# Summing expert results with accumulating DMA instead of gathering them at the end

**Profile.** One profiled execution on the slowest core, in us unless ns is written; L12 is line 12 of the kernel. 1 busy time (PEld: TensorE's weight loads), 2 busy tenths in 40 slices (PEclk: granted clock), 3 DMA queues, 4 the chain that ended last, 5 costly groups with the idle time before them and its releaser, 6 DMA issues.

```text
span 772.5 us, 11825 instructions
## 1 busy us (share of the span) xinstructions
PE 591.7 (77%) x2966; PEld 405.3 (52%) x2982; DVE 418.2 (54%) x878; ACT 263.2 (34%) x493; POOL 175.7 (23%) x209
## 2 busy tenths in 40 slices
PE   3688889898668777588865443898888969997694
PEld 3555555554345554356532332676666747776231
DVE  3565676756337888857874753443443436322143
ACT  3143433434213444413442003343443546332000
POOL 0022333323212333301555250000000000000772
PEclk9777999999786979998787866899999999999699
DMA  6010100000003200710112185325536444332673
GB/s 225 13 52 16 30 25 5 15 17 15 16 1 123 97 14 14 249 77 1 55 55 110 64 317 191 136 83 178 175 94 230 163 165 163 109 97 80 180 236 129
DMA packets 31907, 77.49 MB, mean 100 GB/s; under 512 B 5506, under 2 KB 7172, under 8 KB 30212
## 3 DMA queue, kind: packets, MB, share of 16 engines
q1 hardware_dynamic: 25028, 41.46, 15.8%
q0 software_dynamic: 6848, 35.66, 13.5%
HBM read 47.74 MB, written 29.10 MB: 99 GB/s over the span
## 4 chain that ended last, share of the span: by engine, by line
PE 47%; DVE 12%; issue 11%; DMA 10%; POOL 8%; SPq 5%; ACT 5%; ACTq 1%; DVEq 0%; POOLq 0%
PE pair L458 7%; PE pair L459 6%; PE pair L460 5%; DMA xs_in<-dispatched 4%; DMA w_raw<-in_experts 3%; PE pair L848 2%; PE qkv_ps L458 2%; POOL gathered L1828 2%; PE qkv_ps L460 2%; PE qkv_ps L459 2%; SPq L411 2%; PE out_a L458 2%; PE pair L496 2%; PE pair L534 2%; ACT probs L1483 1%
## 5 line engine op out<-in xcount | busy, mean ns | idle before, releaser
L458 PE MATMUL pair<-w_lo,xsT_hi 128*128 (+1 forms) x160 | 70.7, 442 | 11.2 <-DVE w_lo L1314 8.9
L459 PE MATMUL pair<-w_hi,xsT_lo 128*128 (+1 forms) x160 | 66.4, 415 | 0.0
L460 PE MATMUL pair<-w_hi,xsT_hi 128*128 (+1 forms) x160 | 66.3, 414 | 0.0
L1719 POOL TENSOR_SCALAR_AFFINE_SELECT probs<-probs 128x1024 f32<-128x1024 f32 x32 | 36.1, 1128 | 94.3 <-ACT probs L1483 94.3
L1314 DVE TENSOR_TENSOR w_lo<-w_raw,w_hi (+1 forms) x72 | 45.5, 686 | 21.1 <-ACT w_hi L1614 20.0
L969 DVE TENSOR_REDUCE neg_max<-pair 128x8 f32<-128x1024 f32 x32 | 39.1, 1222 | 30.2 <-PE pair L512 30.2
L1381 DVE TENSOR_TENSOR z<-silu_g,pair 128x256 f32<-128x256 f32 x39 | 16.4, 421 | 70.0 <-ACT silu_g L1666 69.6
L1745 POOL TENSOR_TENSOR xprob<-xprob,xrec 128x512 f32<-128x512 f32 x32 | 33.4, 1050 | 88.9 <-DVE xrec L1104 88.8
L1766 POOL DMA_DIRECT2D w_raw<-in_experts x11 | 6.1, 553 | 174.4 <-issue 174.4
L1614 ACT CAST w_hi<-w_raw (+1 forms) x72 | 39.9, 620 | 16.5 <-DMA w_raw<-in_experts 13.1
L458 PEld LDWEIGHTS pair<-w_lo,xsT_hi 128*128 128x128 f32 x160 | 32.1, 201 | 23.7 <-issue 17.8
(11 more groups left out here) (331 smaller groups left out, 1416.4 us busy)
## 6 DMA issues: line engine op xcount, KB each, us to landing
w_raw<-in_experts POOLq DMA_DIRECT2D x11, 1536.0 KB, 7.2
xs_in<-dispatched SPq DMA_DIRECT2D x41, 256.0 KB, 2.7
slot_results<-y_sb SPq DMA_DIRECT2D x38, 256.0 KB, 2.0
dispatched<-zeros SPq DMA_DIRECT2D x17, 256.0 KB, 2.9
slot_results<-zeros SPq DMA_DIRECT2D x16, 256.0 KB, 2.3
xT<-in_xT SPq DMA_DIRECT2D x8, 256.0 KB, 2.7
x_in<-in_x SPq DMA_DIRECT2D x8, 256.0 KB, 2.7
ctxT<-in_ctxT SPq DMA_DIRECT2D x8, 256.0 KB, 2.7
```

The costliest lines, as they stand in the source:

```text
L458: pe.matmul(out, stat_hi, mov_lo, start=start, stop=False)
L459: pe.matmul(out, stat_lo, mov_hi, start=False, stop=False)
L460: return pe.matmul(out, stat_hi, mov_hi, start=False, stop=stop)
L1719: pool.affine_select(out=pr, in_=pr, pattern=[[0, 2 * REP], [1, 128]], compare_op=ALU.is_ge, fill=0.0, base=0, channel_multiplier=-1).then ...
```

**Timings so far.**

- median of 3 runs: 774.47 us (770.26 to 776.51)
- profiled execution, its own time: 774.1 us
- profiled execution, its span: 772.5 us
- TensorE busy (matmuls): 591.7 us, 77% of the span
- VectorE busy: 418.2 us, 54%
- ScalarE busy: 263.2 us, 34%
- GpSimd busy: 175.7 us, 23%
- chain that ended last, by engine: PE 47%, DVE 12%, issue 11%, DMA 10%, POOL 8%
- store of a sequence's output, issue to landing: 2.8 us

**Computes.**

```python
scores = sigmoid(x @ gate_w.T) + bias            # x: 1024 tokens x 512
topk_w, topk_idx = top_k(scores, 4)              # of 16 experts
topk_w = topk_w / (sum(topk_w) + 1e-20)
cw = sum(one_hot(topk_idx, 16) * topk_w[..., None], axis=1)
g = einsum('th,eih->eti', x, Wg)
u = einsum('th,eih->eti', x, Wu)
z = silu(g) * u                                  # 256 wide
out = einsum('eti,ehi->th', z * cw.T[:, :, None], Wd)
out = out + silu(x @ Sg.T) * (x @ Su.T) @ Sd.T   # the shared expert
result = layernorm(x + out)
```

**Patch.** Every expert result is multiplied by its token's weight in the copy on ScalarE, and added by an accumulating indirect DMA into one of two DRAM tensors of 1024 rows (one for even, one for odd slots). The first starts as `base`, the second as zeros, both stored by SyncE. For this each dispatched row carries 32 more floats: the 16 weights of its token, the token's own row number, and filling. GpSimd takes weight and number out of each loaded slot, issues the add, and issues the load of the next expert in the same loop, with the weights read as one run of 3072 floats for a partition. At the end both tensors are loaded, VectorE adds them and takes the statistics, and ScalarE normalises. The rows of results (`result_rows`), the gathers, the diagonals and their products are gone.

```diff
+ID = D + NE
+XW = D + 2 * NE
...
-    T["xs"] = nc.dram_tensor("dispatched", (NE * REGION + SLOT, D), F32).ap()
-    T["ys"] = nc.dram_tensor("slot_results", ((SLOTS + 1) * SLOT, D), F32).ap()
+    T["xs"] = nc.dram_tensor("dispatched", (NE * REGION + SLOT, XW), F32).ap()
+    T["acc"] = [nc.dram_tensor(f"sums{q}", (TOKENS + SLOT, D), F32).ap() for q in (0, 1)]
...
@@ SyncE
-            with sp.Fori(SURE_STEPS - 1, SLOTS + 1) as t:
-                sp.dma_start(ys_dram[bass.ds(t * SLOT, SLOT), :], zeros[:]).then_inc(padded, 16)
+            sp.dma_start(acc_dram[0][TOKENS:TOKENS + SLOT, :], blank[:, 0:D]).then_inc(base_stored, 16)
+            for b in range(B + 1):
+                sp.dma_start(acc_dram[1][128 * b:128 * (b + 1), :], blank[:, 0:D]).then_inc(base_stored, 16)
+            def store_base(b):
+                sp.wait_ge(base_ready, b + 1)
+                sp.dma_start(acc_dram[0][128 * b:128 * (b + 1), :], base[:, b]).then_inc(base_stored, 16)
+            for b in range(HB):
+                store_base(b)
...
             load_slot(0, 0)
             load_slot(1, 1)
+            for b in range(HB, B):
+                store_base(b)
 
             def step(t, q):
                 sp.wait_ge(xs_turned, t + 1)
+                sp.wait_ge(meta_ready, t + 1)
                 load_slot(t + 2, q)
-                if not isinstance(t, int) or t > 0:
-                    store_slot(t - 1, 1 - q)
...
+            for b in range(B):
+                sp.dma_start(base[:, b], acc_dram[0][128 * b:128 * (b + 1), :]).then_inc(sums_in[b // 2], 16)
+                sp.dma_start(x2[:, b, 0:D], acc_dram[1][128 * b:128 * (b + 1), :]).then_inc(sums_in[b // 2], 16)
+            for b in range(B):
                 sp.wait_ge(out_ready, b + 1)
+                sp.dma_start(T["out"][b], base[:, b]).then_inc(out_in, 16)
...
@@ TensorE
-            for b in range(B):
-                pe.wait_ge(diag_ready, b + 1)
...
-                for j in range(TOPK):
-                    m = pe.matmul(total_ps, diag[b % 2][:, j], gathered[b % 4][:, j], start=False, stop=(j == TOPK - 1))
-                m.then_inc(combined, 1)
...
@@ VectorE
+                link(dve.tensor_tensor(x2[:, bs, D:ID], chosen[:], wide(w_rec[:], NE), ALU.mult))
...
             def statistics(b):
-                dve.wait_ge(combined, b + 1)
-                dve.bn_stats(bn6c[:, b % 2], (score[0], score[1], out_a, out_b)[b % 4][:]).then_inc(stats, 1)
+                dve.wait_ge(sums_in[b // 2], 64)
+                dve.tensor_tensor(base[:, b], base[:, b], x2[:, b, 0:D], ALU.add).then_inc(summed, 1)
+                dve.wait_ge(summed, b + 1)
+                dve.bn_stats(bn6c[:, b % 2], base[:, b]).then_inc(stats, 1)
...
@@ ScalarE
             def y_copy(t, q):
                 act.wait_ge(slot_done, t + 1)
+                act.wait_ge(meta_ready, t + 1)
                 if not isinstance(t, int) or t > 1:
-                    act.wait_ge(y_stored[q], 8 * (t - q))
-                act.copy(y_sb[q][:], (out_a, out_b)[q][:]).then_inc(y_copied, 1)
+                    act.wait_ge(y_added[q], 8 * (t - q))
+                act.activation(y_sb[q][:], (out_a, out_b)[q][:], ACT.Copy, scale=slot_weight[:, bass.ds(t, 1)]).then_inc(y_copied, 1)
...
+            for b in range(B):
+                pair = b // 2
+                act.wait_ge(shift_ready, pair + 1)
+                act.activation(base[:, b], base[:, b], ACT.Identity, bias=shift3[:, pair % 2, b % 2:b % 2 + 1],
+                               scale=rstd3[:, pair % 2, b % 2:b % 2 + 1]).then_inc(out_ready, 1)
...
@@ GpSimd
-                load_weights(T["experts"][bass.ds(e, 1)].rearrange("o p c n -> (o p) c n"), buf)
+                pool.dma_start(w_raw[:, bass.ds(buf, 1)].rearrange("p o c n -> p (o c n)"), T["experts"][bass.ds(e, 1)].rearrange("o p c n -> (o p) (c n)")).then_inc(w_in, 16)
...
-                        pool.wait_ge(slot_done, done)
-                        load_expert(k, j)
...
+            def slot_meta(t, q):
+                e = pool.value_load(tab[0:1, 5, bass.ds(t, 1)], min_val=0, max_val=NE - 1)
+                pool.wait_ge(xs_loaded[q], 8 * (t - q) + 16)
+                pool.tensor_copy(slot_weight[:, bass.ds(t, 1)], xs_in[q][:, bass.ds(e + D, 1)])
+                pool.tensor_copy(slot_id[:, bass.ds(t, 1)], xs_in[q][:, ID:ID + 1]).then_inc(meta_ready, 1)
+
+            def add_results(t, q):
+                if not isinstance(t, int) or t > 1:
+                    pool.wait_ge(y_added[q], 8 * (t - q))
+                pool.wait_ge(meta_ready, t + 1)
+                pool.tensor_copy(slot_rows[q][:], slot_id[:, bass.ds(t, 1)]).then_inc(slot_rows_ready, 1)
+                pool.wait_ge(slot_rows_ready, t + 1)
+                pool.wait_ge(y_copied, t + 1)
+                pool.sem_inc(held)
+                pool.indirect_dma_start(acc_dram[q], bass.IndirectOffsetOnAxis(ap=slot_rows[q][:, 0:1], axis=0), y_sb[q][:], None,
+                                        compute_op=ALU.add).then_inc(y_added[q], 16)
+
+            def load_later_expert(t):
+
+                word = pool.value_load(tab[0:1, 3, bass.ds(t, 1)], min_val=0, max_val=4 * NE)
+                with pool.If(word > 0):
+                    k = (word >> 2) + 1
+                    used = pool.value_load(tab[0:1, 8, bass.ds(k, 1)], min_val=0, max_val=1)
+                    with pool.If(used > 0):
+                        pool.wait_ge(w_in, k * 16 + 16)
+                        buf = pool.value_load(ring[0:1, bass.ds(k, 1)], min_val=0, max_val=SETS - 1)
+                        load_expert(k, buf)
+                    pool.sem_inc(held)
+
+            slot_meta(0, 0)
+            slot_meta(1, 1)
+            pool.wait_ge(base_stored, 16 * 2 * (B + 1))
+
+            def step(t, q):
+                slot_meta(t + 2, q)
+                if not isinstance(t, int) or t > 0:
+                    add_results(t - 1, 1 - q)
+                    load_later_expert(t)
+
+            slot_steps(pool, step, 1)
```

More of the change, by code:

```diff
@@ L78, in tables @@
         "upto_mask": np.broadcast_to((np.arange(NE)[None] <= np.arange(NE)[:, None]).astype(np.float32), (128, NE, NE)),
+        "row_ids": np.arange(B + 1, dtype=np.float32)[None, :] * 128 + np.arange(128, dtype=np.float32)[:, None],
         "slot_no": np.arange(128, dtype=np.float32)[:, None],
+        "ring": (np.arange(NE + 2 * SETS, dtype=np.int32) % SETS)[None],
         "rounds": np.broadcast_to(np.arange(SETS, NE, SETS, dtype=np.float32), (128, len(range(SETS, NE, SETS)))),
@@ L107, in program @@
         probs = under("probs", [128, NKV // 2, 2 * REP, 128])
-        x2 = sb("x2", [128, B, D])
+        x2 = sb("x2", [128, B, XW])
         bias_e = sb("bias_e", [128, NE]); region = sb("region", [128, NE])
         iota16 = sb("iota16", [128, NE]); tri = sb("tri", [128, 128]); tri_bf = sb("tri_bf", [128, 128], BF16)
-        e_score = sb("e_score", [128, HB, NE]); e_eq = sb("e_eq", [128, HB, NE]); e_low = sb("e_low", [128, HB])
+        e_all = sb("e_all", [128, HB, NE]); e_score = sb("e_score", [128, HB, NE]); e_eq = sb("e_eq", [128, HB, NE]); e_low = sb("e_low", [128, HB])
         picked = sb("picked", [128, TOPK, B, NE])
-        weight = sb("weight", [128, TOPK, B]); w_sum = sb("w_sum", [128, HB]); w_rec = sb("w_rec", [128, HB])
+        best = sb("best", [128, HB]); w_sum = sb("w_sum", [128, HB]); w_rec = sb("w_rec", [128, HB])
         chosen = sb("chosen", [128, HB, NE]); chosen_bf = sb("chosen_bf", [128, HB, NE], BF16)
@@ L117, in program @@
         picked_place = sb("picked_place", [128, TOPK, B, NE]); row_f = sb("row_f", [128, TOPK, B])
-        row_of = sb("row_of", [128, TOPK, B], I32); yrow_of = sb("yrow_of", [128, TOPK, B], I32)
-        gathered0 = under("gathered0", [128, TOPK, D])
+        row_of = sb("row_of", [128, TOPK, B], I32); row_ids = sb("row_ids", [128, B + 1])
         x2T_hi = sb("x2T_hi", [128, KC, B // 2, 128], F32R)
-        gathered1 = under("gathered1", [128, TOPK, D])
         x2T_lo = sb("x2T_lo", [128, KC, B // 2, 128], F32R)
@@ L198, in program @@
         passed = sb("passed_experts", [128, NE]); passed_n = sb("passed_n", [128, NE]); over_rounds = sb("over_rounds", [128, len(range(SETS, NE, SETS))])
-        in_use = sb("in_use", [128, NE]); used_to = sb("used_to", [128, NE]); last_used = sb("last_used", [128, 1]); slot_no_2 = sb("slot_no_2", [128, 1])
+        in_use = sb("in_use", [128, NE]); used_to = sb("used_to", [128, NE]); last_used = sb("last_used", [128, 1])
         work = sb("work", [128, 4]); col = sb("col", [128, COLS])
-        tab_f = sb("tab_f", [1, NT + 1]); tab = sb("tab", [1, COLS, NT], I32); pad_f = sb("pad_f", [1, NE]); pad_row = sb("pad_row", [1, NE], I32)
+        ring = sb("ring", [1, NE + 2 * SETS], I32); tab_f = sb("tab_f", [1, NT + 1]); tab = sb("tab", [1, COLS, NT], I32); pad_f = sb("pad_f", [1, NE]); pad_row = sb("pad_row", [1, NE], I32)
         stored_f = sb("stored_f", [1, 2]); stored = sb("stored", [1, 2], I32)
```

(128 more changed lines are left out.)

20 lines of the change are left out of this document (7 added, 13 removed).

**Forecast.** It took TensorE to pace the loop and POOL's 32 gather issues to set the 65.6 us tail. A 36 us tail saves 29 us, the loop gives back 7 us: 751 us predicted, range 738 to 767.

**After the run.** Faster: a run takes 2.9% less time than it did.

The kernel after takes 751.59 us (median of 4 runs, 749.31 to 755.72), against 774.67 us before: a ratio of 0.9711, interval 0.9676 to 0.9745. The profiled execution has a span of 749.0 us, 23.5 us less than before. In both kernels ScalarE copies 38 results, so 38 slots are used here, and not 39.

A forecast was written before the change was run, and what follows sets the result against it.

The forecast's parts named there:

- 29 us gained: Tail after the last copy of a result: 65.6 us before, 36 us after the change, so 29 us go.
- 7 us given back: Slot loop: charged 7 us for adds sharing POOL's queue with weight loads and for the loaded start.
- The 32 indirect gathers: Old tail: POOL issues them one after another, 715.33 to 751.48 us, 1.13 us each, and they set it.
- The new tail takes 36 us: After the last copy: copy 0.60, accumulating transfer under 6, loads about 18, last pair some 9 us, plus waits.
- 18 of them for 4.2 MB at 238 GB/s: New tail: plain loads of 4.2 MB take about 18 us at the rate the old tail already moved.
- the last pair's work: End of the new tail: the last pair's sums, statistics, rstd, ScalarE write and store need some 9 us.
- adds queue behind weight loads: Loop: an add behind a 1.5 MB load may land some 11 us later, just before ScalarE's copy wants its buffer.
- the loaded start: Start: eight base stores join where a slot's load already took 6.74 us; loads behind step 0 wait for them.
- A slot's load that took 6.74 us in the start: Loaded start: a slot's load already took 6.74 us, and eight base stores now join there.
- the shorter routing: Routing stage: it gets shorter, but SP's pad issues end the stage, so nothing comes of it.

**Why the prediction came out at the right time, and where it missed.**

The main cause is the end of the kernel. From the last copy of an expert result to the end the kernel before took 65.6 us, the kernel after 31.9, a gain of 33.7 us; everything up to that copy became 10.2 us longer, and the difference is the 23.5 us between the spans. The forecast was 751 us and 751.59 were measured, but its two terms, 29 us gained and 7 us given back, missed by 4.7 and 3.2 us in opposite directions, and their sum from the kernel before is 752.5 us. That the forecast fell within 1 us is luck.

1. *The 32 indirect gathers, issued by GpSimd from 715.33 to 751.48 us, 1.13 us each, set the old tail.* Right in the main, but misread and incomplete. By 751.48 us 27 were issued; one came every 1.25 us (0.95 us and a gap of 0.30), with two pauses for other work, and the last at 756.49 us. The length of the tail, 65.6 us, doesn't hang on this. With each gather fetching half a row the kernel before took 773.05 us against 776.25 (ratio 0.9975, 0.9942 to 1.0008), so bytes didn't bind. With half the gathers it took 767.61 us, 8.6 us less and not the 18 us of the 16 issues, because TensorE's products, 4.3 us for each sequence, were a second chain almost as long: 36.0 us back to back, in a stretch that took 40.9 us before. The change takes both out of the tail.
2. *The new tail takes 36 us, 18 of them for 4.2 MB at 238 GB/s.* The term that was mis-sized. The rate was taken from the gathers, which were held back by their issues (with half the bytes that window showed 144 GB/s in the same time). SyncE's plain loads moved 325 GB/s with the DMA engines 95% busy, and the tail measured 31.9 us. A rate read where something else is the limit is a lower bound. Nor did the loads set the pace up to the last pair's work, as the forecast had it. The 31.9 us are 6.4 us for the last copy and its add, 6.0 until the first pair of sequences had landed, 12.9 of VectorE's additions and statistics almost without a gap, and 6.7 for the last normalisation and store.
3. *The loop gives 7 us back, since adds queue behind weight loads and hold ScalarE, and since loads collide in the loaded start.* The size was near (10.2 us measured), by luck, and the mechanism wrong. ScalarE waited 2.3 us for adds in the whole loop, the slowest add landed in 8.0 us, and writing the rows instead of adding them gave 750.06 us, with an interval that overlaps. What cost time was that the loads of the next expert's weights moved behind the wait for the copy and the add in GpSimd's own order, 4.9 to 5.3 us after the copy starts instead of 0.1: four slots of experts with few slots took 50.5 us instead of 34.6. With the weights issued ahead of the add the same kernel takes 735.22 us (ratio to the kernel before 0.9461, 0.9412 to 0.9510), 16 us below the kernel after, though the adds then do stand behind the weights.
4. *A slot's load that took 6.74 us in the start stays as it is or gets worse with eight base stores beside it.* Wrong, and not small. The change took the store of results out of SyncE's step, and so loads of rows no longer waited for a copy and fell behind the weights: four such slots took 20.5 us instead of 32.1. In a kernel with the weights issued at once, putting back SyncE's wait alone, without a store, raised the time from 736.00 to 748.08 us, and these slots from 24.0 to 33.8 us. Of the eight base stores four stand between the first two loads and the loop (472.48 to 474.92 us); the next load left at 479.65 us, and its last wait was for GpSimd to take weight and number out of a slot (2.2 us), not for them.
5. *Nothing comes of the shorter routing.* Nothing was gained there, and 2.0 us were lost: the stretch from VectorE's last reduction of row numbers to the issue of the first slot's load, in which SyncE issues the pads, took 32.3 us in the kernel after and 30.3 before. It is 2.0 us longer in all the kernels with the wider rows that were read for it; the pads are 6% larger, but why it grew wasn't tried. The other 1.8 us up to the first copy are within what that point moves from run to run (491.8 to 495.0 us in three kernels that are alike up to there).

The Trainium skill, DMA: Bandwidth & Descriptors, "Issuing engines are not separate DMA queues", says that the time to initiate a DMA is usually small against the DMA itself; of one gather the trace says the same, with 0.95 us to issue and 3.7 us to landing. For 32 of them in a row it isn't enough to go by: their landings overlap and their issues don't, one every 1.25 us, and with the bytes halved the time stayed within its interval. The same page, "Rules for kernel authors", says that a write to bytes which an accumulate is still working on can be lost, and tells to wait for the earlier DMA's semaphore. No run here shows such a loss; the wait on the transfer two slots earlier, and two sums tensors in turn, are what this kernel pays for it, and with 4.8 us to landing the two in turn keep the waits at 2.3 us.

**What to carry to other kernels.**

Price a tail by every chain that runs through it, issues, bytes and products, and ask what binds when the first goes; take a bandwidth only from a stretch that nothing else limits. When work moves into a loop on an engine that issues transfers, look at what stands behind it in that engine's program order: here some 5 us of delay for a 1.5 MB load cost 16 us of 751, and no cost of the added transfers could be told from noise. The same order can also give: taking a waiting store out of a loading engine's step was worth 12 us, measured by putting its wait back without the store.

**What the runs showed of the hardware that was not expected.**

- Indirect gathers of 128 rows took GpSimd 0.95 us each whether a row had 1 or 2 KB; their landing fell from 3.7 to 2.8 us.
- An accumulating indirect transfer of 256 KB took GpSimd 1.57 us and landed in 4.8 us, the plain one 0.98 and 2.8 us. The slowest of 38 adds landed in 8.0 us in the kernel after, and in 7.6 us with the weight loads issued ahead of them.
- A 256 KB load issued 2 us behind a 1.5 MB load from another queue took 6.74 us instead of 2.7, and one of 272 KB, held back on purpose until 1 us behind such a load, 6.63 us.
